# Causal attention: the value products of a step issued whole, between the two maxima chunks

## The chip, the cores and the metric

The kernel runs on one core of one Trainium2 chip, in one launch. The metric is the device time of one execution in microseconds; the figure for a kernel is the median of its runs.

## The reference, cut to what matters

A sequence of 4096 tokens of width 256 goes through three residual branches: half of a two-layer window-attention stack (window 128, 8 heads of 64, and an MLP), a causal attention of 16 heads of 16, and the same stack again. The change lies in the middle branch alone:

```
q = rope(proj(wq, bq)); k = rope(proj(wk, bk)); v = proj(wv, bv)   # 16 heads, 4096 x 16
score = einsum('bhqd,bhkd->bhqk', q, k) / sqrt(16)
score = where(tril, score, -inf)
attn = softmax(score, axis=-1)
out = einsum('bhqk,bhkd->bhqd', attn, v)
```

## The kernel before

Causal attention handles two heads at a time ("head pair", 8 of them, p = 0 to 7) and 512 queries at a time ("group" g, 8 of them). Within a group it goes over the key tiles of 128 keys, j = 0 to 4g + 3. One group and key tile is a *unit*: 144 units a head pair. Two units are a *duo*, here called a step: 72 steps a head pair. A loop on each engine covers six head pairs in three turns of two; the last two pairs are written out behind it.

A step on TensorE (function `body`, engine PE) issues four kinds of work, each for both heads:

- **Maxima chunks** (`item`, `chunk`, line 1123): the scores of 128 queries against up to 512 keys, queries on the partitions, in one of three PSUM banks `d_s` per head, used in turn. VectorE takes each bank's maximum (line 1261, or 1257 where the diagonal has to be masked) and so frees the bank. Before a chunk TensorE waits until both of its banks are read: with three banks that is the first bank of the chunk before. The chunks run 48 ahead of the units that need them, so most belong to later groups or to the next head pair; in the last head pair the last 24 steps have none. When a group's maxima are complete, VectorE reduces them (line 1266), GpSimd splits them (1304, 1306), TensorE turns them (a `max` item, line 1137), VectorE copies them (1271), and SP's queue sends them through DRAM into rows of `q`.
- **Transposed scores** (`scores`, line 1154): keys on the partitions, 512 queries, minus the row maxima, into one of two buffers of `d_st`. On the diagonal the mask is added by two more matmuls (line 1159), and columns left of the diagonal are left out. ACT takes the exponential of both heads in one instruction (line 1223) into one of six buffers of `d_probs`.
- **Value products** (`sum_values`, line 1178): `d_probs` of a step's two units times the values and a column of ones, four matmuls of 32 output rows each (two heads, even and odd tiles), which stand in four column strips of the array, accumulated over a group in `d_o`. They are full fp32, so each matmul of the program is two matmul instructions in the trace. Each covers 256 of the 512 columns: a step's first half of columns comes at its own end, the second half after the first scores of the next step.
- **`sums` items** (line 1142): when a group is done, ACT copies `d_o` out (line 1217), and three steps later TensorE turns the copy and VectorE adds it into `tokens` (1277).

The order of a step's issue is written out by hand: chunk, scores, the second half of the value products of the step before; chunk, scores, the first half of its own value products; then any `max` and `sums` items. All engines work in the order of their own programs and meet at semaphores: `s_made` and `s_read` for the maxima banks, `st_made` and `exp_made` for scores and exponentials, `pv_done` for the buffers of `d_probs`, `o_read` for `d_o`.

Of the kernel before, what the change touches and what calls it, by code (L numbers as in the profile page):

```python
# [36 lines left out]
GT = 4  # L37
NG = NT // GT
GW = GT * P
# [921 lines left out]
NU = len(UNITS)  # L961
NDUO = NU // 2
# [55 lines left out]
def bank_use(p, item, more):  # L1018

    if isinstance(p, int) and p < 0:  # L1020
        return 0, FIRST_USE[item]
    return FIRST_USES + PAIR_USES * p, (PAIR_USE if more else LAST_USE)[item]


def uses_before(n):

    if n >= BANKS:
        return n - BANKS + 1
    return max(j for j in range(-BANKS, 0) if (j + PAIR_USES) % BANKS == n) + 1


PROBS = 6
FREE_ST, FREE_PROBS, FREE_O = 2, PROBS, 1
# [11 lines left out]
def causal_attention(nc, m, sem):  # L1045

    with ExitStack() as ctx:
        def sb(name, shape, dt=F32):
            return ctx.enter_context(nc.sbuf_tensor(name, shape, dt))

        def ps(name, shape, dt=F32):
            return ctx.enter_context(nc.psum_tensor(name, shape, dt))
# [7 lines left out]
        vh = sb("d_v", [P, 2, 2, NT, 32])  # L1060
        probs = sb("d_probs", [P, PROBS, 2, GW])
# [9 lines left out]
        o_ps = ps("d_o", [P, GW])  # L1071
# [11 lines left out]
        def rows(i, count):  # L1083
            return slice(i * HALF, i * HALF + count)

        def first_column(n):
            g, j = UNITS[n]
            return 0 if n <= 1 else P * max(0, j - GT * g)

        @block.sync  # L1090
        def _(sp):
            def max_rows(p, b, g):
                sp.wait_ge(maxT_copied, NG * p + g + 1)
                nc.sync.dma_start(m.max_dram.rearrange("a (t c) -> (a t) c", c=P), maxT[:]).then_inc(max_row_in, 16)
                sp.wait_ge(max_row_in, 16 * (NG * p + g) + 16)
                for i in range(2):
                    nc.sync.dma_start(q[i * HALF + SROWS:i * HALF + MROWS, b, g * GW:(g + 1) * GW].bitcast(F32),
                                      m.max_dram[2 * i:2 * i + 2]).then_inc(max_in, 16)
                pass_gate(sp, sem, max_in, 32 * (NG * p + g) + 32)

            for kind, g, _ in FIRST_ITEMS:
                if kind == "max":
                    max_rows(0, 0, g)

            def body(p, b, turn, more):
                if more:
                    sp.wait_ge(exp_made, FREE_ST + NU * p)
                    load_heads(nc, m, p + 1, 1 - b, slice(0, S))
                for kind, g, ahead in PAIR_ITEMS if more else LAST_ITEMS:
                    if kind == "max":  # L1110
                        max_rows(p + 1 if ahead else p, 1 - b if ahead else b, g)
            pairs(sp, body)

        @block.tensor
        def _(pe):
            def chunk(b, turn, i, base, n):

                t, c = CHUNKS[i]
                w = min(GW, (t + 1) * P - c * GW)
                if i == 0:  # L1120
                    pe.wait_ge(stack_in[b], 16 * 12 * (turn + 1) + (16 * 12 if b == 0 else 0))
                for head in range(2):
                    nc.tensor.matmul(s_ps[:, (n + head) % BANKS, 0:w], q[rows(head, SROWS), b, t * P:(t + 1) * P],  # L1123
                                     k[rows(head, SROWS), b, c * GW:c * GW + w], start=True, stop=True).then_inc(s_made, 1)

            def item(p, b, turn, which, more):

                kind, i, ahead = which
                base, n = bank_use(p, which, more)
                uses = range(n, n + USES[kind])  # L1130
                if not (isinstance(p, int) and p < 0 and uses[-1] < BANKS):
                    pe.wait_ge(s_read, base + max(uses_before(use) for use in uses))
                if kind == "chunk":
                    chunk(1 - b if ahead else b, turn + b if ahead else turn, i, base, n)
                elif kind == "max":
                    pe.wait_ge(split_made, NG * (p + 1 if ahead else p) + i + 1)
                    nc.tensor.transpose(s_ps[0:4 * GT, n % BANKS, 0:P], max_parts[:].rearrange("p i a t -> p (i a t)").bitcast(F32),
                                        m.ident[:]).then_inc(s_made, 1)
                else:
                    pe.wait_ge(o_read, FREE_O + NG * p + i + 1)  # L1140
                    for t in range(GT):
                        mm = nc.tensor.transpose(s_ps[:, n % BANKS, t * P:(t + 1) * P], sums[:, i % 2, t * P:(t + 1) * P], m.ident[:])
                    mm.then_inc(s_made, 1)

            def scores(p, b, n):

                g, j = UNITS[n]
                col = first_column(n)
                if j == 0:
                    pe.wait_ge(max_in, 32 * (NG * p + g) + 32)  # L1150
                pe.wait_ge(exp_made, FREE_ST + NU * p + n - 1)
                diagonal = j >= GT * g
                for head in range(2):
                    mm = nc.tensor.matmul(st[:, n % 2, head, col:GW], k[rows(head, MROWS), b, j * P:(j + 1) * P],  # L1154
                                          q[rows(head, MROWS), b, g * GW + col:(g + 1) * GW], start=True, stop=not diagonal)
                if diagonal:
                    blocks = 2 if n == 1 else 1
                    for head in range(2):
                        mm = nc.tensor.matmul(st[:, n % 2, head, col:col + blocks * P], m.identb[:],
                                              m.cmask[:, 2 - blocks:2].rearrange("p a i -> p (a i)"), start=False, stop=True)  # L1160
                mm.then_inc(st_made, 1)

            def sum_values(p, b, duo, half):

                g, j0 = UNITS[2 * duo]
                if half == 0:
                    pe.wait_ge(exp_made, FREE_ST + NU * p + 2 * duo + 2)
                    if duo == 0:
                        pe.wait_ge(v_in, 2 * p + 2)
                    if j0 == 0:  # L1170
                        pe.wait_ge(o_read, FREE_O + NG * p + g)
                    if j0 == GT * g + 2:
                        return
                for c in range(4):
                    head, odd = c // 2, c % 2
                    n = 2 * duo + odd
                    cols = slice(max(first_column(n), half * GW // 2), (half + 1) * GW // 2)
                    mm = nc.tensor.matmul(o_ps[32 * c:32 * c + 32, cols], vh[:, b, head, j0 + odd], probs[:, n % PROBS, head, cols],  # L1178
                                          start=(j0 == 0 and half == 0), stop=(j0 == GT * g + 2 * half), skip_group_check=True)
                if half == 1:  # L1180
                    mm.then_inc(pv_done, 2)

            pe.sem_inc(pv_done, FREE_PROBS)
            for which in FIRST_ITEMS:
                item(-1, 1, -1, which, True)
            for n in range(2):
                scores(0, 0, n)

            def body(p, b, turn, more):
                for duo in range(NDUO):  # L1190
                    items = [i for i in ITEMS[duo] if more or not i[2]]
                    for j in range(2):
                        for which in items[j:j + 1]:
                            item(p, b, turn, which, more)
                        if duo + 1 < NDUO:
                            scores(p, b, 2 * duo + 2 + j)
                        elif more:
                            scores(p + 1, 1 - b, j)
                        if j == 1:
                            sum_values(p, b, duo, 0)  # L1200
                        elif duo > 0:
                            sum_values(p, b, duo - 1, 1)
                    for which in items[2:]:
                        item(p, b, turn, which, more)
                sum_values(p, b, NDUO - 1, 1)
                item(p, b, turn, ("sums", NG - 1, False), more)
            pairs(pe, body)

        @block.scalar
# [455 lines left out]
```

## Time and profile before

| | |
|---|---|
| median of 3 runs | 5019.95 us (5010.09 to 5020.31) |
| profiled execution | 5051.81 us, span 5050.0 us |
| TensorE matmuls busy | 4361.4 us, 86% of the span, 32256 instructions |
| VectorE busy | 3809.5 us, 75% |
| ACT busy | 2686.9 us, 53% |
| GpSimd busy | 1232.7 us, 24% |
| mean granted TensorE clock | 0.94 of full |

The span is the time from the first to the last instruction of the profiled execution. Busy times are of the whole program, which has several stages with different limits; those of the causal stage are in the rows below. Matmuls overlap in the array, so a group's busy time is less than its count times the mean duration, and the end of a matmul is modelled. In the trace a weight load is a row of its own (PEld).

### The profile page before, as it was taken

Reading aid. Unit: us, or ns where it says so; the run is one execution under the profiler, and the core shown is the slowest. Engines: PE = TensorE matmul, PEld = TensorE weight load, DVE = VectorE, ACT = ScalarE, POOL = GpSimd, SP = SyncE. Lnnn points to the kernel's source line nnn. Section 1 sums busy time; section 2 is a strip of 40 time slices with the busy share of each in tenths; the row PEclk is TensorE's granted clock in tenths of the full one; section 3 lists DMA queues with packets and bytes.
Section 4 is the critical chain, followed back from the end, with each engine's and each line's share of the span. In section 5 each row is a group of like instructions: output and inputs, shape, how many; then the busy total and the mean of one; then the engine's idle time right before and its main releaser. Section 6 shows DMA issues by size and latency. Waiting matters only on the chain. (4 is left out here: it accounts for less than half of the span.)

```text
span 5050.0 us, 100310 instructions
## 1 busy us (share of the span) xinstructions
PE 4361.4 (86%) x32256; PEld 2832.9 (56%) x32256; DVE 3809.5 (75%) x9274; ACT 2686.9 (53%) x5074; POOL 1232.7 (24%) x1285
## 2 busy tenths in 40 slices
PE   5888797888897499989989999997788889888887
PEld 4777686777674233333333333333577767677676
DVE  6888556888558688979878788894788855788855
ACT  5666334666333066757656566774466633566522
POOL 4454104445015100000000000003445400454400
PEclk9999899999999689989989898999899989999999
DMA  2001100001105322020220202001000110000012
GB/s 75 18 17 34 32 15 22 19 17 32 35 28 155 75 25 27 2 27 2 27 27 2 27 2 27 2 2 62 30 19 17 32 35 16 21 19 17 30 38 76
DMA packets 178541, 149.61 MB, mean 30 GB/s; under 512 B 22320, under 2 KB 173456, under 8 KB 176528
## 3 DMA queue, kind: packets, MB, share of 16 engines
q1 hardware_dynamic: 136144, 120.78, 10.3%
q10 hardware_dynamic: 42112, 25.17, 1.7%
q8 instruction: 162, 2.65, 0.2%
q14 instruction: 123, 1.01, 0.1%
HBM read 82.45 MB, written 29.88 MB: 22 GB/s over the span
## 5 line engine op out<-in xcount | busy, mean ns | idle before, releaser
L1223 ACT ACTIVATE d_probs<-d_st 128x1024 f32<-128x1024 f32 (+3 forms) x1152 | 1088.9, 956 | 584.5 <-PE d_st L1154 311.0
L1261 DVE TENSOR_REDUCE d_chunk_max<-d_s 128x1 f32<-128x512 f32 x1792 | 1150.8, 686 | 168.3 <-PE d_s L1123 146.7
L315 ACT ACTIVATE probs_s<-scores_s,nbias_s,rnorm_s 128x256 f32<-128x256 f32 x1024 | 601.0, 589 | 434.7 <-DVE nbias_s L357 434.5
L1178 PE MATMUL d_o<-d_probs,d_v 128*32 128x256 f32 (+1 forms) x8704 | 734.2, 404 | 4.7 <-ACT d_sums L1217 1.8
L1123 PE MATMUL d_s<-d_k,d_q 48*128 48x512 f32 (+3 forms) x2304 | 596.5, 514 | 143.9 <-DVE d_chunk_max L1261 67.0
L1123 PEld LDWEIGHTS d_s<-d_k,d_q 48*128 48x128 f32 x2304 | 230.1, 196 | 659.6 <-DVE d_chunk_max L1261 466.8
L351 DVE CUSTOM_DVE_ANT_0 scores_s<-ring_s,masks 128x256 f32<-128x256 f32 x1024 | 371.6, 417 | 264.3 <-PE ring_s L247 264.3
L1154 PE MATMUL d_st<-d_q,d_k 50*128 50x512 f32 (+3 forms) x2304 | 469.8, 403 | 17.9 <-issue 17.5
L233 PE MATMUL ring_s<-ident,probs_s 128*128 128x128 f32 x2048 | 263.7, 280 | 194.5 <-DVE tokens L393 181.0
L1304 POOL CAST d_max_parts<-d_neg_max 128x8 fp32r<-128x8 f32 x64 | 12.1, 189 | 1616.5 <-DVE d_neg_max L1266 1567.0
L425 POOL TENSOR_TENSOR rnorm_s<-ssq_s,minus_half 128x16 f32<-128x16 f32 x128 | 374.4, 2925 | 26.2 <-POOL ssq_s L421 25.6
L195 PE MATMUL qkv_ps_s<-wqkv_high_s,hT_high_s 128*128 128x512 f32 x768 | 348.0, 453 | 33.0 <-DVE hT_low_s L342 30.3
L1178 PEld LDWEIGHTS d_o<-d_probs,d_v 128*32 128x32 f32 x8704 | 176.7, 110 | 338.3 <-issue 217.5
L310 ACT COPY probsT_s<-ring_s 128x512 f32<-128x512 f32 x512 | 263.2, 600 | 192.9 <-PE ring_s L233 192.8
L566 ACT ACTIVATE gate_s<-ag_ps_s,b 128x512 f32<-128x512 f32 x192 | 132.1, 688 | 426.4 <-PE ag_ps_s L513 426.4
L233 PEld LDWEIGHTS ring_s<-ident,probs_s 128*128 128x128 f32 x2048 | 222.0, 142 | 236.7 <-issue 202.8
L513 PE MATMUL ag_ps_s<-mhT_high_s,w_high_s 128*128 128x512 f32 (+1 forms) x704 | 286.9, 408 | 46.7 <-DVE u_s L583 35.1
L583 DVE SCALAR_TENSOR_TENSOR u_s<-ag_ps_s,b,gate_s 128x512 f32<-128x512 f32 x192 | 143.8, 749 | 219.6 <-ACT gate_s L566 217.1
L195 PE MATMUL qkv_ps_s<-wqkv_high_s,hT_low_s 128*128 128x512 f32 x768 | 307.8, 401 | 0.0
L195 PE MATMUL qkv_ps_s<-wqkv_low_s,hT_high_s 128*128 128x512 f32 x768 | 307.6, 401 | 0.0
L277 PE MATMUL ring_s<-wo,oT_s 128*128 128x256 f32 x1024 | 264.9, 403 | 47.9 <-DVE oT_s L361 44.3
L373 DVE TENSOR_SCALAR probs_s<-probs_s,rsum_s 128x256 f32<-128x256 f32 x1024 | 293.3, 350 | 9.1
(144 smaller groups left out, 8600.5 us busy)
## 6 DMA issues: line engine op xcount, KB each, us to landing
rope_raw_s<-in_rope_dram SPq DMA_DIRECT2D x128, 128.0 KB, 3.4
parts_dram<-c_partsT ACTq DMA_DIRECT2D x32, 512.0 KB, 3.7
d_q<-parts_dram SPq DMA_DIRECT2D x42, 256.0 KB, 11.5
d_k<-parts_dram SPq DMA_DIRECT2D x42, 256.0 KB, 16.5
h_s<-tokens SPq DMA_DIRECT2D x128, 64.0 KB
mlp_h_s<-tokens SPq DMA_DIRECT2D x32, 256.0 KB
h_s<-tokens SPq DMA_DIRECT2D x128, 63.5 KB
mlp_h_s<-tokens SPq DMA_DIRECT2D x32, 254.0 KB
```

What stands on the lines that cost most here:

```text
L195: mm = nc.tensor.matmul(qkv_ps[:, j], hT[high_or_low[0]][:, slot, c], w[high_or_low[1]][:, c, j * INNER:(j + 1) * INNER], start=(n == 0), ...
L233: mm = nc.tensor.transpose(ring[:, PT[n], (2 * i + b) * P:(2 * i + b + 1) * P], probs[:, prv.slot, 2 * n + i, b * P:(b + 1) * P], m.ident[:])
L315: nc.scalar.activation(probs[:, cur.slot, head], scores[:, head], ACT.Exp, bias=nbias[:, cur.slot, head:head + 1], scale=rnorm[:, cur.slot ...
L351: nc.vector.tensor_tensor_reduce(out=scores[:, head], in0=ring[:, SC[n // 2][i], n % 2 * 2 * P:(n % 2 + 1) * 2 * P], in1=mask, scale=1.0, ...
L373: nc.vector.tensor_scalar(probs[:, cur.slot, head], probs[:, cur.slot, head], rsum[:, cur.slot, head:head + 1], None, ALU.mult).then_inc(s ...
L425: nc.gpsimd.tensor_tensor(rnorm[:, cur.slot], ssq[:, cur.slot], m.minus_half[:, 0:2 * WH], ALU.pow).then_inc(sem.rnorm_made, 1)
L513: mm = nc.tensor.matmul(ag_ps[0:rows, c % 2, half], w1[parts[0]][:, k, col:col + rows], hT_parts[parts[1]][:, k], start=(n == 0), stop=(n ...
L1123: nc.tensor.matmul(s_ps[:, (n + head) % BANKS, 0:w], q[rows(head, SROWS), b, t * P:(t + 1) * P], k[rows(head, SROWS), b, c * GW:c * GW + w ...
L1154: mm = nc.tensor.matmul(st[:, n % 2, head, col:GW], k[rows(head, MROWS), b, j * P:(j + 1) * P], q[rows(head, MROWS), b, g * GW + col:(g + ...
L1178: mm = nc.tensor.matmul(o_ps[32 * c:32 * c + 32, cols], vh[:, b, head, j0 + odd], probs[:, n % PROBS, head, cols], start=(j0 == 0 and half ...
L1223: nc.scalar.activation(probs[:, n % PROBS, :, col:GW], st[:, n % 2, :, col:GW], ACT.Exp).then_inc(exp_made, 1)
L1261: nc.vector.tensor_reduce(largest, s, AX.X, ALU.max).then_inc(s_read, 1)
```

## The change

`sum_values` loses its halves: a step's value products are four matmuls over all 512 columns (or those right of the diagonal). They are issued in the next step, between its two chunks. Both transposed scores of a step follow its second chunk, one after the other; `max` and `sums` items come behind them as before. The number of bytes moved and the values computed stay the same.

```diff
@@ -1160,25 +1160,21 @@
                                               m.cmask[:, 2 - blocks:2].rearrange("p a i -> p (a i)"), start=False, stop=True)
                 mm.then_inc(st_made, 1)
 
-            def sum_values(p, b, duo, half):
+            def sum_values(p, b, duo):
 
                 g, j0 = UNITS[2 * duo]
-                if half == 0:
-                    pe.wait_ge(exp_made, FREE_ST + NU * p + 2 * duo + 2)
-                    if duo == 0:
-                        pe.wait_ge(v_in, 2 * p + 2)
-                    if j0 == 0:
-                        pe.wait_ge(o_read, FREE_O + NG * p + g)
-                    if j0 == GT * g + 2:
-                        return
+                pe.wait_ge(exp_made, FREE_ST + NU * p + 2 * duo + 2)
+                if duo == 0:
+                    pe.wait_ge(v_in, 2 * p + 2)
+                if j0 == 0:
+                    pe.wait_ge(o_read, FREE_O + NG * p + g)
                 for c in range(4):
                     head, odd = c // 2, c % 2
                     n = 2 * duo + odd
-                    cols = slice(max(first_column(n), half * GW // 2), (half + 1) * GW // 2)
-                    mm = nc.tensor.matmul(o_ps[32 * c:32 * c + 32, cols], vh[:, b, head, j0 + odd], probs[:, n % PROBS, head, cols],
-                                          start=(j0 == 0 and half == 0), stop=(j0 == GT * g + 2 * half), skip_group_check=True)
-                if half == 1:
-                    mm.then_inc(pv_done, 2)
+                    mm = nc.tensor.matmul(o_ps[32 * c:32 * c + 32, first_column(n):GW], vh[:, b, head, j0 + odd],
+                                          probs[:, n % PROBS, head, first_column(n):GW],
+                                          start=(j0 == 0), stop=(j0 == GT * g + 2), skip_group_check=True)
+                mm.then_inc(pv_done, 2)
 
             pe.sem_inc(pv_done, FREE_PROBS)
             for which in FIRST_ITEMS:
@@ -1192,17 +1188,16 @@
                     for j in range(2):
                         for which in items[j:j + 1]:
                             item(p, b, turn, which, more)
+                        if j == 0 and duo > 0:
+                            sum_values(p, b, duo - 1)
+                    for j in range(2):
                         if duo + 1 < NDUO:
                             scores(p, b, 2 * duo + 2 + j)
                         elif more:
                             scores(p + 1, 1 - b, j)
-                        if j == 1:
-                            sum_values(p, b, duo, 0)
-                        elif duo > 0:
-                            sum_values(p, b, duo - 1, 1)
                     for which in items[2:]:
                         item(p, b, turn, which, more)
-                sum_values(p, b, NDUO - 1, 1)
+                sum_values(p, b, NDUO - 1)
                 item(p, b, turn, ("sums", NG - 1, False), more)
             pairs(pe, body)
 
```

## Rows read from the trace of the kernel before

**Rows 1.** Costliest groups: line, operation, count, busy us, mean ns, idle before and releaser.

```profile
L1178 PE MATMUL d_o<-d_probs,d_v 128*32 128x256 f32 (+1 forms) x8704 | 734.2, 404 | 4.7 <-ACT d_sums L1217 1.8
L1123 PE MATMUL d_s<-d_k,d_q 48*128 48x512 f32 (+3 forms) x2304 | 596.5, 514 | 143.9 <-DVE d_chunk_max L1261 67.0
```

**Rows 2.** Stretches: us, busy by engine, clock, DMA; sum is of six slow ones.

```profile
1800.00:3455.00 1655.00, 1549.05 (x13828) 592.55 (x13832) 1361.09 (x2833) 1102.96 (x1195) 30.68 (x130) 0.93 0.10 14
2940.00:3060.00 120.00, 114.18 (x1077) 43.33 (x1077) 108.94 (x235) 87.18 (x92) 2.34 (x12) 1.00 0.01 2
2859.50:2927.80 68.30, 67.18 (x376) 23.50 (x374) 40.05 (x77) 30.62 (x35) 0.78 (x4) 0.50 0.11 13
sum 211.80, PE 188.79 PEld 67.78 DVE 113.17 ACT 84.48 POOL 1.95; mean PE 31.46 PEld 11.30 DVE 18.86 ACT 14.08 POOL 0.33
```

**Rows 3.** Who waited for line 1261: us, times.

```profile
  PEld d_s L1123: 466.8, 870
```

**Rows 4.** In order of time, full clock: start us, us, engine, line, count, idle.

```profile
2713.47 0.50 PE L1123 MATMUL d_s<-d_k,d_q 48*128 48x512 f32 x2
2713.58 0.19 PEld L1154 LDWEIGHTS d_st<-d_q,d_k 50*128 50x128 f32 x2
2713.81 0.40 PE L1154 MATMUL d_st<-d_q,d_k 50*128 50x512 f32 x2
2714.14 0.64 PE L1178 MATMUL d_o<-d_probs,d_v 128*32 128x256 f32 x8
2714.25 1.02 ACT L1223 ACTIVATE d_probs<-d_st 128x1024 f32<-128x1024 f32 x1 [0.26 <-PE d_st L1154]
2714.75 0.50 PE L1123 MATMUL d_s<-d_k,d_q 48*128 48x512 f32 x2
2715.28 0.69 DVE L1261 TENSOR_REDUCE d_chunk_max<-d_s 128x1 f32<-128x512 f32 x1
```

**Rows 5.** In order of time: a window projection; value products ahead of sums.

```profile
451.69 1.67 PE L277 MATMUL ring_s<-wo,oT_s 128*128 128x256 f32 x7
2705.57 0.64 PE L1178 MATMUL d_o<-d_probs,d_v 128*32 128x256 f32 x8
2706.14 0.66 PE L1142 MATMUL d_s<-ident,d_sums 128*128 128x128 f32 x4
```

**Rows 6.** In order of time: a half step at half clock.

```profile
2896.17 0.79 PE L1123 MATMUL d_s<-d_k,d_q 48*128 48x512 f32 x2
2896.77 0.63 PE L1154 MATMUL d_st<-d_q,d_k 50*128 50x512 f32 x2
2897.32 1.08 PE L1178 MATMUL d_o<-d_probs,d_v 128*32 128x256 f32 x8
2898.33 0.69 PE L1123 MATMUL d_s<-d_k,d_q 48*128 48x384 f32 x2
```

**Rows 7.** In order of time: chunks around a narrow chunk, and around diagonal scores.

```profile
2711.07 0.39 PE L1123 MATMUL d_s<-d_k,d_q 48*128 48x256 f32 x2
2712.19 0.50 PE L1123 MATMUL d_s<-d_k,d_q 48*128 48x512 f32 x2
2717.31 0.50 PE L1123 MATMUL d_s<-d_k,d_q 48*128 48x512 f32 x2
2718.77 0.50 PE L1123 MATMUL d_s<-d_k,d_q 48*128 48x512 f32 x2
2720.17 0.45 PE L1123 MATMUL d_s<-d_k,d_q 48*128 48x384 f32 x2
```

**Rows 8.** Waits of TensorE, 1800 to 3455 us: us in total, times, longest.

```profile
PE d_st L1154 <- issue: 17.5, 4, 8.4
PE d_s L1123 <- issue: 8.4, 2, 4.5
```

**Rows 9.** In order of time: exponentials in the last steps.

```profile
3435.62 5.00 ACT L1223 ACTIVATE d_probs<-d_st 128x1024 f32<-128x1024 f32 x5
```

**Rows 10.** In order of time: a stall ahead of the longest slow stretch.

```profile
2858.29 0.51 PE L1154 MATMUL d_st<-d_q,d_k 50*128 50x512 f32 x2 [1.33 <-issue]
```
## The prediction

> **What bounds the kernel now.** I read the groups of instructions first, then stretches of the causal stage, then who waited for whom, then single steps in order of time. The change touches only the main loop of causal attention, about 1800 to 3455 us. A step of it ("duo": two maxima chunks A and B, two transposed scores S and S', one value product V) runs 576 times; 2304 chunk matmuls less the 96 of the 48 chunks ahead are two chunks in 552 of them, and 24 steps at the end have none [rows 1]. V has 8704 matmul instructions: 136 half products of 8 for each of 8 head pairs [rows 1].
>
> In the loop TensorE is busy 94% and VectorE 82%; in a stretch at full clock 95% and 91% [rows 2]. That doesn't say who waits, so look at the waits: TensorE's chunk loads wait mostly for VectorE's reads of the maxima, 467 us in 870 waits [rows 3].
>
> The order of time shows why [rows 4]. A half step at full clock is chunk at 2713.47, S at 2713.81, half V at 2714.14, next chunk at 2714.75: 1.28 us. A chunk fills two of three banks, so the next one needs this one's first bank again and waits until it has been read. That chain is: chunk 0.50, to the read's start 0.03 (2714.75 + 0.50, read at 2715.28), read 0.69; the 0.06 that is missing to 1.28 is the way back to TensorE. TensorE's own work is a little less: V to what follows it takes 0.57 where nothing holds it (2705.57 to 2706.14, [rows 5]) instead of 0.61, so 0.34 + 0.33 + 0.57 = 1.24. So at full clock the loop is a chain chunk, read, chunk of 1.28 us twice a step, 2.56, with TensorE filling it almost evenly. At half clock TensorE alone is the bound: 0.60, 0.55 and 1.01 make 2.16, 4.32 a step [rows 6].
>
> **The change, part by part.**
>
> *Fewer instructions.* 576 whole products of 8 matmuls are 4608, so 4096 matmuls and as many loads go. Streaming doesn't: a pass of 256 columns in full fp32 takes 0.215 us start to start (seven in 1.67 us, the last 0.38 long, [rows 5]), so a whole V is the half's 0.57 plus two passes' 0.43 = 1.00, against 2 x 0.57 = 1.14. Bounds: 0.86 (four passes alone) to 1.14 (nothing saved).
>
> *The place of V, and S with S'.* Now TensorE's work between A and B is A and the whole V, and between B and the next A it is S and S'. A to V isn't in the trace: at least 0.34 as from chunk to S, at most that plus the 0.12 that S to V (0.33) takes beyond S's 0.21 of streaming, 0.46. I take 0.44 (a chunk's own load 0.11, read off as S's load following at 2713.58, plus 0.33), near the upper end since V, as after S, needs the array empty [rows 4]. A to B is then 0.44 + 1.00 = 1.44, over the chain's 1.28. B to the next A is 0.34 for B and twice about 0.23 for S and S', 0.8 of work, but the chain still asks 1.28: three banks hold one chunk and a half, so VectorE can't have been given work ahead. A step becomes 2.72 instead of 2.56: **+0.16**. TensorE saves time in one half and can't use it; it overfills the other. Bounds: 0.34 + 0.86 = 1.20 is under the chain, so 0; 0.46 + 1.14 = 1.60, so +0.32.
>
> How many of 72 steps of a head pair pay it, from the code: not the 8 that follow a group's end (their V is the narrow diagonal one), not the 16 whose first half carries a diagonal score and takes 1.46 already (2717.31 to 2718.77, [rows 7]), not some 8 behind a group's last masked chunk, where VectorE is late. 40 remain: +6.4 us. Against it, 8 second halves with a diagonal score fall from 1.40 (2718.77 to 2720.17, [rows 7]) to the chain's 1.28, -1.0; and 16 narrow chunks in second place, 1.12 where 256 wide [rows 7], can come down by some 0.06, -1.0. Net 4.4 per 72 steps, 34 us over 552.
>
> *The half clock.* Six stretches of the loop, 212 us, ran at a granted 0.50 [rows 2], the lower level, 1.2 GHz. Less 15 us in which TensorE stood without instructions they hold 197 / 4.32 = 46 steps. There the new step is A to V 0.72 (0.60 plus 0.12), V 1.01 + 2 x 0.43 = 1.87, then the chain from B, 0.79 + 0.03 + 0.69 + 0.06 = 1.57: 4.16, 0.16 less [rows 6]. That is 46 x 0.16, -7, and these 46 steps don't pay the 0.06 average, -3.
>
> *Instruction supply.* TensorE stood still for "issue" six times, 17.5 + 8.4 = 26 us, the four longest in the first steps after the loop's two jumps back [rows 8]. Of a step's some 52 load and matmul instructions 16 go, so a third of this could: 0 to -8, I take -3. The Trainium skill, page "Runtime: NRT & Kernel Launch", section "Instruction fetch mechanics", says that crossing to the next 16 KiB of instructions is mostly hidden; by it this term would be 0 and the sum +24. The stalls in the trace show that here it isn't always.
>
> *The rest costs nothing.* ACT gets S and S' together: two exponentials are 2.0 us (five to a 5.0 us row, [rows 9]) within 2.72, the second ends 2.5 us after S starts, and the next S' that needs its bank comes 2.72 + 0.23 after; if that cover of 0.45 were gone, S' would wait the difference. V's wait for its exponentials is a step later than before, so it is past. The copy of a group's sums gets a whole step before the next group's V; that wait vanishes, but the chain sets those halves too, so 0. The transposes of maxima and sums keep their place after the step's S', their order among the banks is the same, and SP's and POOL's queues get theirs in the same order; the maxima return steps ahead of their use. In the 24 last steps ACT is the bound at 1.0 us an exponential, and stays it [rows 9].
>
> *Sum:* 34 - 7 - 3 - 3 = **+21 us** on the profiled execution's 5051.8 (its span is 5050.0), so 5073. The three timed runs lie 32 us lower, at 5019.95; other stages weigh the same, and fewer cold stretches there would make the loss a little larger. **Prediction 5042.**
>
> **Rivals.**
> 1. *Supply sets the time, and the change is faster.* The stall of 1.33 us at 2858.29 [rows 10] is followed by the longest slow stretch, 68.3 us from 2859.5 [rows 2]. With 16 of 52 instructions gone the stalls may not happen. All six away: -26, and four of the six slow stretches follow such stalls, 161 us of the 212, less 15 of standing: 146 / 4.32 = 34 steps that take 2.72 instead, -54. With the +34 of the loop: -46, 4974. It decides against me from 34 us on, that is once the long stretch (16 steps, -25) and one jump's stalls go. Against it: the jumps themselves stay, and the timed runs, 32 us lower, probably have less of this to lose.
> 2. *No change.* V's loads hide fully, A to B is 1.34: 40 x 0.06 less 2 is 0.4 a head pair, 3 us, less 13: 5010. For it: TensorE's work in a step falls by some 0.3. Against it: every S to V in the trace pays its 0.12.
> 3. *The clock falls more often.* TensorE will now stand for some 0.45 us in every step. Gaps of that size stood in full-clock stretches only now and then; each 100 us more at the lower level cost 100 x (1 - 2.72/4.16) = 34. A tenth of the loop more, 165 us, gives 5042 + 57 = 5099. The Trainium skill, "TensorE: Matmul & The Clock Gate", section "A second HAM failure mode: psum-queue depth-cycling", tells of a kernel whose clock kept switching because TensorE idled briefly at each turn of its PSUM banks. The trace of before, with shorter waits at the same place, held 1.00 for 120 us [rows 2], so it doesn't bear this out so far.
> 4. *V whole costs two halves* (1.14): 40 x 0.30 less 2 is 10 a head pair, 77 - 13 = +64, 5084.
>
> **How the numbers follow.** Forecast 0.65, with its own range of 5026 to 5060; rival 1 enough to win 0.13 (4974 to 5009); rival 2 0.12; rival 3 0.06; rival 4 0.04. About 0.2%, 10 us, is what a measurement tells from no change. Below 5010: rival 1 and a bit of rival 2, 0.15. Within: the rest of rival 2 and the forecast's low end, 0.18. Above 5030: 0.67. Eight in ten: 5003 to 5067; left out are most of rival 1's wins below it, and above it rivals 3 and 4.
>
> **What would show it.** Right: full-clock steps alternate, about 1.44 from A to B and 1.28 from B to A, V rows of 512 columns with 0.45 between passes, TensorE idle before A for VectorE's read, none before B; VectorE idle before B's read for TensorE. Half-clock steps of 4.16. Wrong: a step of 2.56 or less at full clock (then chunk B isn't late, or the chain is shorter than I read), or the "issue" stalls and the slow stretches gone.

## The result

The changed kernel takes 5051.01 us, the median of 8 runs (5030.22 to 5077.10), against 5020.13 us for the kernel before beside it (8 runs, 5010.09 to 5031.56). The ratio is 1.0067, 95% interval 1.0039 to 1.0096: slower by some 31 to 34 us. The prediction was 5042, 22 us slower, with a range of 5003 to 5067.

The profiled execution of the changed kernel took 5051.84 us, span 5049.9, the same as that of the kernel before (5051.81). Two single executions can't show the loss, for a reason given at the end of this section. What they do show is the step.

The groups of the page that answer to [rows 1], of after: line, operation, count, then busy us, mean ns, and idle before with its releaser.

```profile
L1123 PE MATMUL d_s<-d_k,d_q 48*128 48x512 f32 (+3 forms) x2304 | 588.4, 507 | 255.9 <-DVE d_chunk_max L1256 141.5
L1174 PE MATMUL d_o<-d_probs,d_v 128*32 128x512 f32 (+3 forms) x4608 | 612.8, 594 | 0.1
```

There are 4608 value matmuls instead of 8704, 594 ns long on average instead of 404. The chunks' idle time grew from 144 to 256 us, and VectorE's read (L1256 is L1261 of before) is what ends most of it. Who waited for that read, answering to [rows 3] (us, times):

```profile
  PEld d_s L1123: 698.3, 815
```

A step at full clock, answering to [rows 4], in order of time (start us, us, engine, line, operation, count, idle before it). As in the prediction, A and B are a step's two maxima chunks, S and S' its transposed scores, V its value product:

```profile
2713.78 0.51 PE L1123 MATMUL d_s<-d_k,d_q 48*128 48x512 f32 x2 [0.33 <-DVE d_chunk_max L1256]
...
2714.22 1.06 PE L1174 MATMUL d_o<-d_probs,d_v 128*32 128x512 f32 x8
...
2715.21 0.50 PE L1123 MATMUL d_s<-d_k,d_q 48*128 48x512 f32 x2
...
2715.55 0.63 PE L1154 MATMUL d_st<-d_q,d_k 50*128 50x512 f32 x4
2715.99 1.02 ACT L1218 ACTIVATE d_probs<-d_st 128x1024 f32<-128x1024 f32 x1 [1.37 <-PE d_st L1154]
...
2716.49 0.50 PE L1123 MATMUL d_s<-d_k,d_q 48*128 48x512 f32 x2 [0.31 <-DVE d_chunk_max L1256]
```

A to B is 2713.78 to 2715.21, 1.43 us, without a wait on B. B to the next A is 1.28, and A has stood 0.31 us for VectorE. Together 2.71 instead of 2.56. A to V takes 0.44 (2713.78 to 2714.22), V to B 0.99, and both scores go in one row of 0.63. The read VectorE owes is the same as before; TensorE now brings every other chunk 0.15 us late and waits at the one between.

The same at half clock, answering to [rows 6]: A, B, the next A.

```profile
2422.62 0.80 PE L1123 MATMUL d_s<-d_k,d_q 48*128 48x512 f32 x2
...
2425.21 0.79 PE L1123 MATMUL d_s<-d_k,d_q 48*128 48x512 f32 x2
...
2426.78 0.80 PE L1123 MATMUL d_s<-d_k,d_q 48*128 48x512 f32 x2
```

2.59 and 1.57 make 4.16, where before a step took twice the 2.16 of [rows 6], 4.32.

Summed over a stretch: the first chunk of step 33 and that of step 70 (counted from 1) of the fourth head pair, all at full clock, before and then after:

```profile
2505.13 0.50 PE L1123 MATMUL d_s<-d_k,d_q 48*128 48x512 f32 x2
2606.39 0.50 PE L1123 MATMUL d_s<-d_k,d_q 48*128 48x512 f32 x2
```

```profile
2516.98 0.50 PE L1123 MATMUL d_s<-d_k,d_q 48*128 48x512 f32 x2 [0.47 <-DVE d_chunk_max L1252]
2620.67 0.50 PE L1123 MATMUL d_s<-d_k,d_q 48*128 48x512 f32 x2 [0.32 <-DVE d_chunk_max L1256]
```

101.26 us became 103.69: +2.43 in 37 steps, +0.066 a step, 36 us if all 552 steps pay the same.

The loop as a whole and its slow stretches, answering to [rows 2] (us, busy by engine with counts, granted clock, DMA share, GB/s; the sum is over the ten stretches of the loop of after at 0.50):

```profile
1800.00:3455.00 1655.00, 1458.12 (x9766) 532.47 (x9764) 1358.92 (x2828) 1051.14 (x1193) 30.70 (x130) 0.95 0.10 13
sum 157.00, PE 132.07 PEld 46.63 DVE 80.11 ACT 51.14 POOL 0.00; mean PE 13.21 PEld 4.66 DVE 8.01 ACT 5.11 POOL 0.00
```

The slow stretches of this execution add up to 157 us, where the six of [rows 2] have 212. Those six leave out a seventh of the profile before, at the loop's start:

```profile
1798.00:1811.70 13.70, 13.70 (x79) 4.72 (x77) 8.04 (x17) 6.87 (x8) 0.00 (x0) 0.50 0.01 2
```

The change has 3.4 us at that place (from 1794.5), so it is 160 us against 225. 65 us fewer at some 0.37 a microsecond (1 - 2.71/4.32) give back 24 us, which together with the shorter slow steps and stalls (160 / 4.16 x 0.16 = 6; 4.5, below) hides 35 of the 36 in this one pair of profiles. TensorE's waits for "issue", that is for nothing that the profile shows, answering to [rows 8]:

```profile
PE d_s L1123 <- issue: 21.4, 4, 6.4
```

21.4 us in four, at 2199, 2214, 2636 and 2651 us, all behind the two jumps back, where before had 22.9 in four; its two short ones (1.6 and 1.3 us) are gone.

**The clock in the timed runs.** The runs come with their mean granted clock: the 8 of the changed kernel, and 52 of the kernel before, taken on three chips beside the experiments below. Of the 52, one at 0.951 took 4994.59 us and one at 0.939 took 5038.73: 3.7 us for each 0.001. A line through all 52 has a slope of 3.6, one through the 8 of the changed kernel 3.7. At 0.945 the lines stand at 5016.4 and 5053.3, 37 us apart (on each chip by itself the kernel before stands between 5015 and 5017 there). The mean clock was 0.9457 before and 0.9448 after. So the loss in the timed runs is about what the steps at full clock add up to, and the clock gave nothing back there. It also shows that the profile before was no typical run: at its clock of 0.940 the line has 5034, and it took 5051.8.

### The profile page after: what moved, and what is told of

It reads as the page before. It is cut to its first block and busy times, and to the rows that moved or that the text cites. A ratio compares the mean times of both kernels' runs of the same rounds, so it can differ in the third digit from the quotient of the medians.

```text
span 5049.9 us, 92104 instructions
## 1 busy us (share of the span) xinstructions
PE 4276.2 (85%) x28160; PEld 2776.2 (55%) x28160; DVE 3806.0 (75%) x9274; ACT 2637.0 (52%) x5074; POOL 1232.5 (24%) x1285
## 3 DMA queue, kind: packets, MB, share of 16 engines
q1 hardware_dynamic: 136144, 120.78, 10.3%
q14 instruction: 123, 1.01, 0.1%
## 5 line engine op out<-in xcount | busy, mean ns | idle before, releaser
L1218 ACT ACTIVATE d_probs<-d_st 128x1024 f32<-128x1024 f32 (+3 forms) x1152 | 1037.6, 952 | 696.9 <-PE d_st L1154 419.9
L1256 DVE TENSOR_REDUCE d_chunk_max<-d_s 128x1 f32<-128x512 f32 x1792 | 1151.7, 686 | 183.7 <-PE d_s L1123 135.6
L1123 PE MATMUL d_s<-d_k,d_q 48*128 48x512 f32 (+3 forms) x2304 | 588.4, 507 | 255.9 <-DVE d_chunk_max L1256 141.5
L1123 PEld LDWEIGHTS d_s<-d_k,d_q 48*128 48x128 f32 x2304 | 226.8, 193 | 933.3 <-DVE d_chunk_max L1256 683.1
L1174 PE MATMUL d_o<-d_probs,d_v 128*32 128x512 f32 (+3 forms) x4608 | 612.8, 594 | 0.1
L1154 PE MATMUL d_st<-d_q,d_k 50*128 50x512 f32 (+3 forms) x2304 | 398.5, 404 | 2.7 <-ACT d_probs L1218 2.6
L1252 DVE CUSTOM_DVE_ANT_0 d_masked<-d_s,d_past 128x128 f32<-128x128 f32 (+3 forms) x512 | 236.0, 489 | 70.3 <-PE d_s L1123 57.3
```

The lines of the kernel that those rows point to most:

```text
L1174: mm = nc.tensor.matmul(o_ps[32 * c:32 * c + 32, first_column(n):GW], vh[:, b, head, j0 + odd], probs[:, n % PROBS, head, first_column(n):GW],
L1218: nc.scalar.activation(probs[:, n % PROBS, :, col:GW], st[:, n % 2, :, col:GW], ACT.Exp).then_inc(exp_made, 1)
L1256: nc.vector.tensor_reduce(largest, s, AX.X, ALU.max).then_inc(s_read, 1)
```

## The experiments

Each ratio is to the kernel before, run on the same chip: medians 5011 (first four), 5015 (next four) and 5019 us (last three). Code is cut to the lines of the edit. My theory: the whole V overfills the half step between A and B, while the chain chunk, read, chunk holds the other at 1.28. Rivals: the value product's lateness, the two scores together, instruction supply, the clock.

**1. halves_same_place: 5048.51 us, ratio 1.0083 (1.0053 to 1.0112).**

Order A, both halves of V, B, both scores. Against the kernel before:

```diff
+                        if j == 0 and duo > 0:
+                            sum_values(p, b, duo - 1, 0)
+                            sum_values(p, b, duo - 1, 1)
+                    for j in range(2):
                         if duo + 1 < NDUO:
                             scores(p, b, 2 * duo + 2 + j)
                         elif more:
                             scores(p + 1, 1 - b, j)
-                        if j == 1:
-                            sum_values(p, b, duo, 0)
-                        elif duo > 0:
-                            sum_values(p, b, duo - 1, 1)
                     for which in items[2:]:
                         item(p, b, turn, which, more)
+                sum_values(p, b, NDUO - 1, 0)
                 sum_values(p, b, NDUO - 1, 1)
```

> The changed kernel with the value product as two halves of 256 columns issued one behind the other in the new place, so the number of TensorE instructions is that of the kernel before and the order that of the changed one. Theory: A to B is 0.43 + 3 x 0.24 + 0.33 = 1.48 instead of 1.43, the step 2.76, some 40 of 72 steps in 552 give +15 us: 5055 to 5075. Rival, instruction supply decides: the two short stalls of the kernel before (1.6 and 1.3 us) come back and with them slow stretches, so up to +30 more, 5080 or above.

In order of time, A, the two halves, B:

```profile
2604.36 0.50 PE L1123 MATMUL d_s<-d_k,d_q 48*128 48x512 f32 x2 [0.21 <-DVE d_chunk_max L1258]
2604.79 1.07 PE L1178 MATMUL d_o<-d_probs,d_v 128*32 128x256 f32 x16
2605.80 0.50 PE L1123 MATMUL d_s<-d_k,d_q 48*128 48x512 f32 x2
```

A to B is 1.44, only 0.01 more than with whole products and not the 1.48 expected, and the time lies 7 us under the range stated: 16 matmuls of 256 columns in one go lose almost nothing to their loads. So the prediction's saving of 0.14 us in V doesn't come from wholeness; it comes from entering V once a step instead of twice. Of the change, the order costs all of the loss, and the size of the products is worth nothing to speak of. The issue stalls came back to 27.4 us in six (TensorE stood for "issue" 17.1 us at L1178 and 10.3 at L1123), yet the time is that of the change, where they were 21.4: the supply rival falls here.

**2. v_after_score: 5230.71 us, 1.0428 (1.0384 to 1.0472).** Order A, score, V, B, score.

```diff
                     for j in range(2):
                         for which in items[j:j + 1]:
                             item(p, b, turn, which, more)
-                        if j == 0 and duo > 0:
-                            sum_values(p, b, duo - 1)
-                    for j in range(2):
                         if duo + 1 < NDUO:
                             scores(p, b, 2 * duo + 2 + j)
                         elif more:
                             scores(p + 1, 1 - b, j)
+                        if j == 0 and duo > 0:
+                            sum_values(p, b, duo - 1)
```

> Order chunk A, score, whole value product, chunk B, score: the scores apart again as in the kernel before, the value product whole. Theory: A to B is 0.34 + 0.33 + 1.00 = 1.67 us and B to the next A 1.28, step 2.95, 0.24 more than the changed kernel in about 45 of 72 steps: some +80, 5110 to 5150. Rival, the scores together are what costs: apart, the time goes back towards 5020.

In order of time, A, B and the next A at full clock:

```profile
2601.14 0.50 PE L1123 MATMUL d_s<-d_k,d_q 48*128 48x512 f32 x2 [0.55 <-DVE d_chunk_max L1255]
...
2602.80 0.50 PE L1123 MATMUL d_s<-d_k,d_q 48*128 48x512 f32 x2
...
2604.09 0.50 PE L1123 MATMUL d_s<-d_k,d_q 48*128 48x512 f32 x2 [0.54 <-DVE d_chunk_max L1255]
```

A to B is 1.66 and B to A 1.29, 2.95 as expected: scores apart don't help, and every piece put beside the whole V in one half is paid in full. The time is 80 us above the range. The plain step was right, but nearly all steps pay: in the sixth head pair, at full clock, steps 33 to 70 take 112.05 us (3076.67 to 3188.72), and 103.75 in the changed kernel (2945.41 to 3049.16), 0.22 a step where I had counted 0.24 in 45 of 72. Before they take 101.26 (2956.97 to 3058.23), which makes 161 us over 552. The mean clock in the runs was 0.931 to 0.938; 0.012 lower is another 43 us by the slope above. Together that is 204 of the 220.

**3. v_second: 5263.80 us, 1.0508 (1.0476 to 1.0541).** Order A, both scores, B, V.

```diff
-                    for j in range(2):
-                        for which in items[j:j + 1]:
-                            item(p, b, turn, which, more)
-                        if j == 0 and duo > 0:
-                            sum_values(p, b, duo - 1)
+                    for which in items[0:1]:
+                        item(p, b, turn, which, more)
                     for j in range(2):
                         if duo + 1 < NDUO:
                             scores(p, b, 2 * duo + 2 + j)
                         elif more:
                             scores(p + 1, 1 - b, j)
+                    for which in items[1:2]:
+                        item(p, b, turn, which, more)
+                    if duo > 0:
+                        sum_values(p, b, duo - 1)
```

> Order chunk A, both scores, chunk B, whole value product: the whole V stands in the second half, the scores together in the first. Theory: A to B 1.28 by the chain, B to the next A 1.43, step 2.71 as in the changed kernel, 5040 to 5065. Rival, both scores together at the step's end (late for ACT) are what costs: with the scores early it returns towards 5020.

In order of time, B, V, the next A, both scores, the next B:

```profile
2615.86 0.50 PE L1123 MATMUL d_s<-d_k,d_q 48*128 48x512 f32 x2 [0.30 <-DVE d_chunk_max L1257]
2616.29 1.06 PE L1174 MATMUL d_o<-d_probs,d_v 128*32 128x512 f32 x8
2617.29 0.50 PE L1123 MATMUL d_s<-d_k,d_q 48*128 48x512 f32 x2
2617.62 0.63 PE L1154 MATMUL d_st<-d_q,d_k 50*128 50x512 f32 x4
2618.57 0.50 PE L1123 MATMUL d_s<-d_k,d_q 48*128 48x512 f32 x2 [0.31 <-DVE d_chunk_max L1257]
```

And around the end of a group, ACT and TensorE:

```profile
2520.18 0.59 ACT L1213 COPY d_sums<-d_o 128x512 f32<-128x512 f32 x1 [2.83 <-PE d_o L1174]
...
2520.66 3.86 ACT L1219 ACTIVATE d_probs<-d_st 128x1024 f32<-128x1024 f32 x4
...
2521.75 1.71 PE L1154 MATMUL d_st<-d_q,d_k 50*128 50x512 f32 x4 [0.92 <-ACT d_probs L1219]
...
2523.81 1.94 PE L1174 MATMUL d_o<-d_probs,d_v 128*32 128x512 f32 x8
```

The quiet step is the mirror image, 1.43 from B to the next A and 1.28 from A to B: the theory's place holds. The time is 200 us above it, for a reason I had not seen: at each group's end ACT's copy of the sums (L1213) stands ahead of the next exponentials, and V now comes last in its step, so ACT idles 2.83 us and the scores wait for it. Over the kernel ACT stands 178 us ahead of the 64 copies, where it stands 5 in the changed kernel and 66 in the kernel before. Behind 53 of the 64 a stretch at the lower clock begins before the next copy; in the changed kernel that is so for 12, in the kernel before for 8. The mean clock of the runs is 0.909 to 0.914. As a test of the scores' place it is spoiled; what its quiet steps show stands.

**4. halves_spread: 5191.19 us, 1.0362 (1.0326 to 1.0397).** Order A, half V, score, B, half V, score, both halves a step late. Against the kernel before:

```diff
                         for which in items[j:j + 1]:
                             item(p, b, turn, which, more)
+                        if duo > 0:
+                            sum_values(p, b, duo - 1, j)
                         if duo + 1 < NDUO:
                             scores(p, b, 2 * duo + 2 + j)
                         elif more:
                             scores(p + 1, 1 - b, j)
-                        if j == 1:
-                            sum_values(p, b, duo, 0)
-                        elif duo > 0:
-                            sum_values(p, b, duo - 1, 1)
                     for which in items[2:]:
                         item(p, b, turn, which, more)
+                sum_values(p, b, NDUO - 1, 0)
                 sum_values(p, b, NDUO - 1, 1)
```

> The changed kernel with the value product back in two halves of 256 columns, one behind each chunk and ahead of each score, still a step late. Overfilled half (my theory): chunk to half V 0.43, half V to score 0.57, score to the next chunk about 0.24, together 1.24 us, under the chain's 1.28; the step is 2.56 again and the time that of the kernel before, 5010 to 5030. Rival, what costs is that V comes a step late and ahead of the scores: it stays near the changed kernel, 5040 to 5060, with steps of about 2.7.

In order of time, A, B and the next A; then the longest slow stretch (columns as in [rows 2]):

```profile
2580.05 0.41 PE L1123 MATMUL d_s<-d_k,d_q 48*128 48x512 f32 x2
...
2581.29 0.44 PE L1123 MATMUL d_s<-d_k,d_q 48*128 48x512 f32 x2
...
2582.56 0.44 PE L1123 MATMUL d_s<-d_k,d_q 48*128 48x512 f32 x2
```

```profile
2468.00:2577.20 109.20, 107.30 (x572) 38.56 (x572) 61.19 (x120) 44.71 (x51) 0.78 (x4) 0.50 0.22 26
```

The step at full clock is 2.51 us (2580.05 to 2582.56), so the overfilled half is gone with the halves apart, as the theory has it. The time isn't that of the kernel before, and the range was missed by 160 us: the 37 steps of the stretch above take 103.33 us (2599.46 to 2702.79), 31 over 552, as halves with a diagonal score grew to about 1.5, and the clock was low far longer, once 109 us on end. Mean clock in the runs 0.913 to 0.922: 0.028 lower, some 100 of the 180 us. The other 50, and why the clock stays down in this order, are open.

**5 and 6. short_reads_before: 4935.01 us, 0.9828 (0.9799 to 0.9858); short_reads_after: 4895.00 us, 0.9759 (0.9730 to 0.9788).**

Both kernels leave the right half of each unmasked chunk out of its maximum:

```diff
-                            nc.vector.tensor_reduce(largest, s, AX.X, ALU.max).then_inc(s_read, 1)
+                            nc.vector.tensor_reduce(largest, s[:, 0:w // 2], AX.X, ALU.max).then_inc(s_read, 1)
```

> The kernel before, with VectorE's unmasked maxima taken over the left half of each chunk only (the right half of the columns is left out of the maxima; TensorE's work is unchanged). Theory: the read falls from 0.69 to about 0.38, the chain chunk, read, chunk from 1.28 to 0.97, under TensorE's own 1.24, so the half step is 1.24: -0.04 in some 90 of 144 halves over 7.7 head pairs, about -28, 4985 to 5005. Rival, TensorE's clock or supply sets the time: within 10 us of 5020.

> The changed kernel with the same shortened maxima. Theory: A to B stays 1.43, TensorE's own, B to the next A falls with the chain from 1.28 to 0.97, step 2.40: -0.3 in most steps, -100 to -140, 4910 to 4950, and so below the same edit of the kernel before: the order of the two kernels turns round. Rival, the change costs TensorE or ACT time of its own: it stays some 30 us above the kernel before with the same edit.

In order of time, the changed kernel with short reads, B, A and the next B:

```profile
2600.06 0.50 PE L1123 MATMUL d_s<-d_k,d_q 48*128 48x512 f32 x2
...
2601.07 0.50 PE L1123 MATMUL d_s<-d_k,d_q 48*128 48x512 f32 x2
...
2602.50 0.50 PE L1123 MATMUL d_s<-d_k,d_q 48*128 48x512 f32 x2
```

With the read short the order of the two kernels turns round, 40 us in favour of the change, and B to the next chunk falls to 1.01 while A to B stays 1.43: the chain was what held that half. Both times lie under their ranges, by 50 and 15 us. In the kernel before the plain half step is the 1.24 expected (chunks at 2471.48 and 2472.72), but steps that I hadn't counted gained too: the 37 take 96.48 us (2459.63 to 2556.11) instead of 101.26. The turn-round owes less to the plain steps than I had said: over the 37 the changed kernel takes as long, 96.55 (2433.66 to 2530.21), so steps with diagonals, maxima and sums eat up what its plain ones gain. Of the 40 us the higher clock (mean 0.9548 against 0.9483) accounts for 23 by the slope above; the other 17 stay open.

**7. head_waits_after: 5014.82 us, 0.9996 (0.9974 to 1.0018).**

```diff
                 for head in range(2):
+                    if not (first and n + head < BANKS):
+                        pe.wait_ge(s_read, base + uses_before(n + head))
...
-                if not (isinstance(p, int) and p < 0 and uses[-1] < BANKS):
+                first = isinstance(p, int) and p < 0
+                if kind != "chunk" and not (first and uses[-1] < BANKS):
                     pe.wait_ge(s_read, base + max(uses_before(use) for use in uses))
```

> The changed kernel, where each head's chunk matmul waits for its own bank alone instead of both waiting for both. Theory: the second head's matmul still waits for the read of B's first bank and stands ahead of V on TensorE, so A to B 1.43 behind it and the step 2.71 stay: 5040 to 5065. Rival, the coarse wait for both banks is what makes whole V dear: the first head's chunk feeds VectorE early, steps fall towards 2.5, time 4990 to 5025.

In order of time, A, V, B, the next A:

```profile
2499.80 0.98 PE L1125 MATMUL d_s<-d_k,d_q 48*128 48x512 f32 x2
2500.70 1.06 PE L1177 MATMUL d_o<-d_probs,d_v 128*32 128x512 f32 x8
2501.70 0.50 PE L1125 MATMUL d_s<-d_k,d_q 48*128 48x512 f32 x2
...
2502.51 0.98 PE L1125 MATMUL d_s<-d_k,d_q 48*128 48x512 f32 x2
```

The plain step stays at 2.71 us (2499.80 to 2502.51), as the theory says: the second head still waits for B's first bank (the first row lasts 0.98), and V stands behind it. Yet the time is 36 us under the changed kernel's 5051 (on another chip), 25 under my range and inside the rival's, though not by the rival's shorter steps. Some 15 of it is the clock (mean 0.949 against 0.945), and in the 37 steps from 33 to 70 the time fell from 103.69 to 102.65 (2485.30 to 2587.95), 16 us over 552: the steps with maxima, sums or narrow chunks gained, where I had counted on the plain ones alone.

**8. head_waits_before: 4973.97 us, 0.9911 (0.9881 to 0.9942).** The same edit in the kernel before.

> The kernel before, where each head's chunk matmul waits for its own bank alone. Theory: VectorE finds the first head's bank ready when it ends a read, so the chain loosens and TensorE's 1.24 or VectorE's two reads at 1.22 set the half step: 2.46 to 2.50 a step, -20 to -40, 4980 to 5000; if the two heads no longer run beside each other in the array, TensorE's half grows by up to 0.2 and it is slower, up to 5090. Rival, the chain isn't the bound: within 10 us of 5020.

In order of time, three chunks, A, B and the next A:

```profile
2488.20 0.50 PE L1125 MATMUL d_s<-d_k,d_q 48*128 48x512 f32 x2
...
2489.43 0.54 PE L1125 MATMUL d_s<-d_k,d_q 48*128 48x512 f32 x2
...
2490.70 0.51 PE L1125 MATMUL d_s<-d_k,d_q 48*128 48x512 f32 x2
```

2.50 a step (2488.20 to 2490.70), 100.05 us for the 37 steps (2474.02 to 2574.07) instead of 101.26, 18 over 552. Of the 41 us off the time some 12 are the clock (0.949 against 0.9457). Loosening the chain pays in both orders, and with it in both, on one chip, the change still costs 41 us (5014.82 against 4973.97).

**9 to 11. The loop written out: unrolled_before 4987.41 us, 0.9949 (0.9919 to 0.9979); unrolled_after 4988.67 us, 0.9946 (0.9922 to 0.9970); unrolled_head_waits 4938.66 us, 0.9858 (0.9823 to 0.9893).**

```diff
-            with eng.Fori(0, NPAIR // 2 - 1) as turn:
-                for b in range(2):
-                    body(2 * turn + b, b, turn, True)
-            body(NPAIR - 2, 0, NPAIR // 2 - 1, True)
-            body(NPAIR - 1, 1, NPAIR // 2 - 1, False)
+            for p in range(NPAIR):
+                body(p, p % 2, p // 2, p < NPAIR - 1)
```

The last of the three is the kernel before with the edit of 7 and 8 as well.

> The kernel before with the loop over head pairs written out on every engine, so there are no jumps back. Theory: the two jumps' stalls of TensorE (8 to 14 us each in the profiles) and part of the slow stretches behind them go: -25 to -60, 4955 to 4990. Rival, the stalls at these places come from the transfers of the next head pair's q and k and not from the jump: within 10 us of 5015.

> The changed kernel written out in the same way. Theory: what the change costs is the step at full clock, 0.06 us on average over 552 steps, so it lies 30 to 40 us above the written-out kernel before, at 4985 to 5030. Rival, the loss comes from stalls at the jumps and what the clock does behind them: the two written-out kernels lie within 15 us of each other.

> The kernel before, written out, with each head's chunk matmul waiting for its own bank alone. Theory: the looser chain gives its 40 us here too, as it is at work in the steps at full clock: 4915 to 4950. Rival, the head waits helped by the stalls at the jumps and the clock behind them: within 15 us of the written-out kernel before.

The waits of TensorE for "issue" in the written-out kernel before, one of 2.1 us where the loop had six of 25.9 [rows 8]; there are none in the written-out change. So the stalls came from the jumps and not, as the rival has it, from the transfers, which are still there:

```profile
PE d_o L1175 <- issue: 2.1, 1, 2.1
```

The chunks of steps 33 and 70 of the fourth head pair, before and after, both written out:

```profile
2488.82 0.50 PE L1120 MATMUL d_s<-d_k,d_q 48*128 48x512 f32 x2
2588.29 0.50 PE L1120 MATMUL d_s<-d_k,d_q 48*128 48x512 f32 x2
```

```profile
2478.44 0.50 PE L1120 MATMUL d_s<-d_k,d_q 48*128 48x512 f32 x2 [0.46 <-DVE d_chunk_max L1249]
2580.45 0.50 PE L1120 MATMUL d_s<-d_k,d_q 48*128 48x512 f32 x2 [0.31 <-DVE d_chunk_max L1253]
```

99.47 against 102.01: the step costs +2.54 here as well, 38 us over 552. (Both also lost 1.7 to 1.8 us against their looped selves in these steps, between the jumps, so writing the loop out saves more than the stalls.) But the two kernels take the same time; the theory's 30 to 40 us fell, and the rival's condition, within 15 us, is met. What offsets them is in the clocks of the runs: a mean of 0.9463 before and 0.9536 after, 0.0073 or 26 us by the slope; at 0.945 they would be 4991 and 5019, 28 apart. So the step's price is there, and without jumps the change gets it back from the clock. In the two profiles the loop's eight slow stretches (all at 0.50) add up, before and after, to

```profile
sum 143.50, PE 138.27 PEld 50.31 DVE 85.24 ACT 62.28 POOL 0.40; mean PE 17.28 PEld 6.29 DVE 10.66 ACT 7.79 POOL 0.05
```

```profile
sum 68.20, PE 64.11 PEld 24.02 DVE 40.92 ACT 20.32 POOL 0.00; mean PE 8.01 PEld 3.00 DVE 5.11 ACT 2.54 POOL 0.00
```

That is 75 us fewer, 28 at 0.37 each, and a credit that the timed runs of the looped kernel don't show. Where the clock falls is the same in both: seven of the eight begin in the first three steps of a head pair, one in each of the last seven. In the looped change it is so too, jump or not. The third head pair, written out with the change (columns as in [rows 2]):

```profile
2179.20:2183.60 4.40, 2.95 (x24) 1.17 (x20) 1.77 (x4) 2.54 (x3) 1.27 (x2) 1.00 0.81 121
2183.60:2190.40 6.80, 6.03 (x28) 2.37 (x26) 4.08 (x10) 1.27 (x3) 0.00 (x0) 0.50 1.03 116
```

These steps have diagonal scores, and TensorE is busy for 2.95 of the 4.40 us ahead of the fall. The transfers that run there (the share of 1.03) aren't needed for it: at the last head pair's start the share is 0.00, and the clock falls as well. What differs is how long it stays down at these places: with the change 7 to 17 us written out, 10 to 31 in the loop. Why it is longer in the loop, at most of the places without a jump too, stays open; the stalls behind the jumps are no longer than before's, 21.4 us against 22.9.

unrolled_head_waits came out in its range and beats both kernels: 81 us under the kernel before that it was timed beside (5019), some 112 under the changed kernel (on another chip), 49 under the written-out kernel before.

## Why the prediction was right

- *The bound* was read rightly: chunk, read, chunk at 1.28 us. Short reads lower it (5, 6), a wait for each head loosens it (8).
- *A to B at 1.44, B to A at 1.28, a step of 2.72*: 1.43, 1.28 and 2.71. The terms: A to V 0.44 (0.44 in the trace), V whole 1.00 (0.99), S to S' about 0.23 (the pair's row grows from 0.40 to 0.63).
- *4.4 us a head pair, 34 in all*: the stretch gives 36, and the runs at equal clock 37. Step by step (69 of the 72 that both traces have at full clock, each as the median over the head pairs) the difference adds up to 4.4.
- *Half clock, 4.16 a step*: 4.16. *Supply, -3*: the issue waits went from 25.9 to 21.4 us, -4.5, of which 2.9 by the two short ones.
- *The sum, +21 or +22*, is some 10 us short of the 31 to 34: the full-clock term alone is the loss, and the credits of 13 us don't show. Each is there in the trace (4.16 against 4.32; 4.5 us less of stalls), but they were sized on one profiled execution, which was no typical run, and the six slow stretches they count left out a seventh. Why the timed runs show nothing of them, at equal clock either, is open. That 5051 is nearer to the full-clock term alone, 5054, than to 5042 is no merit of the sum.
- *V whole saves 0.14 us*: the number was right and the reason wrong; experiment 1 gets it with halves.
- *Rival 1* (supply and the clock behind it) did not win in the looped kernel, and written out (9, 10) the two kernels draw, with almost no supply stalls in either, so it is the clock half of that rival that has something to it. The forecast has no such term, and for the written-out kernels it would have been wrong. *Rival 3*, a clock that falls more often, isn't seen in the change itself (160 us at half clock, 225 before), but two other orders of the same work (3, 4) fell to it. Rivals 2 and 4 fall to the measured 1.43.

## What to carry to other kernels

Where two engines alternate over a ring that holds a chunk and a half, an uneven split of the producer's work pays its excess in the full half and gets nothing for the empty one, so group work for fewer switches only if the halves stay under the ring's chain. Loosen the chain first: a wait for each bank instead of for the pair was worth more (41 us) than any order tried. Compare kernels whose runs differ in granted clock at equal clock, or by the steps in a trace, before explaining a difference of half a per cent. Then ask whether the clock is the kernel's own doing: written out, the change ran at 0.9536 against 0.9463, and that was worth as much as its dearer steps.

## What the hardware showed that I had not expected

- The spread of the runs is mostly the clock: 3.6 to 3.7 us for each 0.001 of its mean, in both kernels. 0.001 of a 5020 us span is 10 us at the lower level, half the speed.
- A jump back in a loop of this length stalls TensorE by up to 8.4 us at a time; with the loop written out the stalls went from 26 to 2 us and the time down by 0.5%. Steps far from the jump got shorter too (101.26 to 99.47 us for 37), so the stalls aren't all of that; how the two share it is open.
- Short stalls are dear behind the clock: in v_second a wait of ACT at each group's end came with a mean clock 0.034 under that of the kernel before, some 125 of its 253 us by the slope. Yet in the changed kernel a stand of 0.31 us in every plain step left it at full clock for the whole of the 103.69 us above.
